# The last layer's matrix prepared inside the diffusion loop, and recurrent turns that open with the preceding turn's tanh and output

## The chip, the cores and the metric

The kernel runs on one core of one Trainium2 chip. The metric is the device time of one execution in microseconds (us); several runs are made and their median is given. A profile was taken of one execution. The engines are TensorE (PE, with its weight loads as PEld), VectorE (DVE), ScalarE (ACT), GpSimd (POOL) and SyncE (SP, which issues most DMAs). They run side by side, each through its own queue in order, and wait for each other on semaphores.

## The reference

`x` holds 16 batches of 512 nodes with 128 features, `adj` is 512 x 512. Four graph layers follow each other, each on the normalized and rectified `x`, each added to `x`:

```python
h = jnp.maximum(_layernorm(x, axis=-1), 0.0)
x = x + _L0_gnn_ref(h, adj, ...)      # normalized adjacency, two dense layers with batch norms
h = jnp.maximum(_layernorm(x, axis=-1), 0.0)
x = x + _L1_gnn_ref(h, adj, ...)      # two graph convolutions, then LSTMs over windows of 1, 2, 3 and 4 nodes
h = jnp.maximum(_layernorm(x, axis=-1), 0.0)
x = x + _L2_gnn_ref(h, adj, ...)      # eight Euler steps of a diffusion
h = jnp.maximum(_layernorm(x, axis=-1), 0.0)
x = x + _L3_gnn_ref(h, adj, adj, ...) # three convolutions with the matrix adj * adj and W1, W2, W3
```

One step of an LSTM, of which the last output of a window replaces the node:

```python
g = x_t @ Wih.T + h @ Whh.T + bias
i, f, gg, o = jnp.split(g, 4, axis=-1)
c = jax.nn.sigmoid(f) * c + jax.nn.sigmoid(i) * jnp.tanh(gg)
h = jax.nn.sigmoid(o) * jnp.tanh(c)
```

## The kernel before

All operands of matmuls are float32 values split in two rounded parts, `hi` and `lo` (`sb2`); `products` (lines 54 to 58) makes three matmuls of each product, hi by hi, hi by lo and lo by hi, so the lines 56, 57 and 58 carry nearly all of PE's work. ScalarE usually copies a result out of a PSUM bank as `hi`, and VectorE subtracts it from the bank to give `lo`. `aggregate` (lines 223 to 227) is one batch times a 512 x 512 matrix: 12 matmuls of 512 columns. There are eight PSUM banks. The program is a chain of stages, each a block with its own semaphores; at a boundary all engines meet and the semaphores of the stage are cleared (lines 75 to 84). The order on each engine is written out by hand.

**The recurrent stage** (lines 1005 to 1278). `spans` are the skips p = 1 to 4; a turn is p time steps for two streams s = 0 and 1, in the order (t0, s0), (t0, s1), (t1, s0) and so on. p = 2 has four turns, p = 3 four (with 340 columns), p = 4 two. The gates of stream s lie in the banks 4s to 4s + 3. A step's gates are I, G, O at t = 0 and F, I, G, O later. PE (lines 1133 to 1160) makes the input products of each gate, and for O at t = 0 first waits until the stream's old output has been made from that bank (`s_hf`, line 1149); for O at t > 0 it waits for the split of the step before (`s_h`, line 1147). ScalarE (lines 1179 to 1188) applies the gates' functions (line 1172) and the cell's tanh (line 1177). At the first step of a turn with p > 1 it takes all three gates first and then the tanh of the step before, which is the preceding turn's last step of stream 1. VectorE (lines 1226 to 1241) makes the new cell (lines 1203 to 1210), the output (line 1216) and its split (lines 1221 and 1223); at the first step of a turn the new cell comes ahead of the preceding output.

**The diffusion stage** (lines 1288 to 1614). PE transposes the recurrent result H batch by batch (`h_turn`, line 1338; four transposes each, in three banks), and VectorE adds it to `x` (`add_x`). Between them PE makes the second and third power of the diffusion matrix P in eight tiles (`power_tile`, four banks). Then come quads of four batches: `y` makes a batch's transpose and its products with P and P squared, `w` combines them (36 matmuls of 384 columns), and two rounds of the cubed matrix (`apply_cube`, four tiles of 12 matmuls each) go over the whole quad, on Z and then on Z1 (lines 1390 to 1410). VectorE adds the first round to the second part of w (line 1546), ScalarE makes Z1's hi (line 1462), VectorE its lo (line 1549), and after the second round VectorE adds into `x` (line 1555). In the last quad there is no next `y` to lie between the rounds. `adj` is overwritten by P earlier and is loaded again at the start of this stage (line 1329). GpSimd splits the norms (`ln_split`) and adds the residual (line 1489).

**The preparation stage** (lines 1618 to 1673). VectorE and GpSimd square `adj`, PE transposes it (16 transposes, line 1645), ScalarE and VectorE split it into `WqT`; the three weights are loaded and split.

**The last layer** (lines 1676 to 1958). It begins with the aggregates `u1(0, 0)` and `u1(0, 1)` of the first pair of batches, whose norm the diffusion stage has made, and with the norm of the second pair (`ln_stats`, `ln_std`, `ln_rstd`, `ln_apply`, and `ln_split` on GpSimd). PE then takes `h1(0, 0)`, `h1(0, 1)` and `u1(1, 0)`, and goes on pair by pair.

Of the kernel before, what the change touches and what calls it, by code (L numbers as in the profile page):

```python
# [3 lines left out]
def graph_stack_kernel(nc, d):  # L4
# [20 lines left out]
    P = 128  # L25
# [34 lines left out]
    with ExitStack() as top:  # L60
# [8 lines left out]
        windows = [sorted(nc.free_semaphores)[38 * n:38 * (n + 1)] for n in range(4)]  # L69
# [919 lines left out]
        PT = sb2(l2, "PT", [P, NT, N], side="right")  # L989
        chain = sb(l2, "chain", [P, (STEPS + 1) * 3 * D], side="right")  # L990
# [8 lines left out]
        def F_and_R(i):  # L999
            return C[:, STEPS - i, 0:2]  # L1000

# [3 lines left out]
        with stage() as c:  # L1005
# [95 lines left out]
            def _(pe):  # L1101
# [95 lines left out]
            def _(dve):  # L1197
# [28 lines left out]
                def turn(w, i):  # L1226
                    for n, (t, s) in enumerate(w.steps):
# [54 lines left out]

        P2T = sb2(l2, "P2T", [P, NT, N])
        P3T = sb2(l2, "P3T", [P, NT, N])
# [3 lines left out]
        with stage() as c:  # L1288
# [16 lines left out]
            s_adj = sem(c, "adj_loaded_again")  # L1305
            s_y = sem(c, "l2_y_done")
# [14 lines left out]
            H_BANKS = (0, 3, 6)  # L1321
            POW_BANKS = (1, 2, 4, 5)
# [4 lines left out]
            @block.sync  # L1327
            def _(sp):
                sp.dma_start(adj[:], d["adj"].rearrange("(t p) n -> p t n", p=P)).then_inc(s_adj, 16)
                sp.wait_ge(s_adj, 16)  # L1330

            @block.tensor
            def _(pe):
                def h_turn(b):
                    if b >= len(H_BANKS):
                        pe.wait_ge(s_hx, b - len(H_BANKS) + 1)
                    for t in range(NT):
                        last = nc.tensor.transpose(bank[H_BANKS[b % len(H_BANKS)]][:, t * P:(t + 1) * P], H[:, b, t * P:(t + 1) * P], ident[:])
                    last.then_inc(s_ht, 1)

                def power_tile(n):
                    if n >= NT:
                        pe.wait_ge(s_powlo, max(NT, n - len(POW_BANKS) + 1))
# [46 lines left out]
                def quad(g, more):  # L1390
# [21 lines left out]
                h_turn(0)  # L1412
                h_turn(1)
                for n in range(2 * NT):
# [7 lines left out]
                pe.wait_ge(s_powlo, 2 * NT - 2)  # L1422
# [553 lines left out]
```

## Time and profile before

| | |
|---|---|
| time, median of three runs | 1243.81 us (1242.18 to 1244.7) |
| profiled execution | 1242.77 us, its span 1240.7 us |
| PE busy | 1166.7 us, 94% of the span |
| PEld, DVE, ACT, POOL busy | 975.1, 692.5, 571.2, 338.0 us |
| mean granted clock of TensorE | 0.977 of full |

The span runs from the first to the last instruction of the profiled execution; all times below are counted from its start. A row of the timeline has the start and the duration in us, the engine, the line of the kernel, the operation, output and inputs by the names of the program, the shape and how many instructions it stands for; in brackets stands the idle time of the engine before it and what ended it. PE's records overlap, since the matmuls are pipelined. PEclk is the clock that TensorE was granted, as a share of full speed; it has two levels, 0.50 (1.2 GHz) and 1.00 (2.4 GHz).

### The profile page before, as it was taken

How to read it: one execution, taken by the hardware profiler on the slowest of the kernel's cores; microseconds unless marked ns; L12 is line 12 of the kernel's file. 1: busy time of each engine (PE TensorE's matmuls, PEld its weight loads, DVE VectorE, ACT ScalarE, POOL GpSimd, SP SyncE). 2: the span in 40 equal slices, each digit the busy share in tenths (PEclk: the TensorE clock that was granted, in tenths of full speed). 3: DMA queues.
4: the chain of work that ended last, by engine and by line, in shares of the span. 5: the costliest groups of instructions: out<-in, count | busy, mean ns of one | idle time of the engine just before them, and what ended most of it. 6: DMA issues, size and time to landing. Idle time of an engine off the chain costs nothing. (4 is left out here: it accounts for less than half of the span.)

```text
span 1240.7 us, 16556 instructions
## 1 busy us (share of the span) xinstructions
PE 1166.7 (94%) x5524; PEld 975.1 (79%) x5524; DVE 692.5 (56%) x1576; ACT 571.2 (46%) x1071; POOL 338.0 (27%) x372
## 2 busy tenths in 40 slices
PE   5898789998999999989999999998699999999998
PEld 4684468877777998778888989887588888888886
DVE  6775767756766777766644534544444334343332
ACT  4787655547876766651321222311153244244231
POOL 1340022268649995401220222211011001001000
PEclk9898999999999999989999999998799999999999
DMA  9000000000000000000000000000000100100101
GB/s 259 30 1 0 0 1 0 1 1 1 1 1 1 1 1 1 1 35 1 1 1 0 0 0 0 0 1 1 30 1 1 34 0 0 34 0 0 34 1 34
DMA packets 15804, 15.75 MB, mean 13 GB/s; under 512 B 1117, under 2 KB 10890, under 8 KB 15754
## 3 DMA queue, kind: packets, MB, share of 16 engines
q1 hardware_dynamic: 14520, 14.70, 3.9%
q8 instruction: 29, 0.48, 0.2%
q10 hardware_dynamic: 1234, 0.40, 0.1%
q14 instruction: 21, 0.17, 0.0%
HBM read 10.90 MB, written 4.19 MB: 12 GB/s over the span
## 5 line engine op out<-in xcount | busy, mean ns | idle before, releaser
L174 POOL CAST HN_hi<-XN 128x512 fp32r<-128x512 f32 x61 | 37.3, 611 | 681.2 <-ACT XN L166 511.7
L1172 ACT ACTIVATE bank<-bank,lstm_bias 128x512 f32<-128x512 f32 (+1 forms) x180 | 108.3, 611 | 48.4 <-PE bank L58 47.1
L166 ACT ACTIVATE XN<-X,shift,rstd 128x128 f32 (+1 forms) x256 | 104.9, 483 | 4.3 <-DVE shift L158 4.3
L56 PE MATMUL bank<-lstm_x_hi,WihT_hi 128*128 128x512 f32 (+1 forms) x252 | 95.5, 379 | 9.3 <-DVE H L1216 5.3
L57 PE MATMUL bank<-lstm_x_lo,WihT_hi 128*128 128x512 f32 (+1 forms) x252 | 93.2, 370 | 0.0
L58 PE MATMUL bank<-lstm_x_hi,WihT_lo 128*128 128x512 f32 (+1 forms) x252 | 93.0, 369 | 0.0
L1063 POOL TENSOR_TENSOR lstm_x_lo<-H,lstm_x_hi 128x512 fp32r<-128x512 f32 (+1 forms) x72 | 90.7, 1259 | 5.8
L176 POOL TENSOR_TENSOR HN_lo<-XN,HN_hi 128x512 fp32r<-128x512 f32 x61 | 78.9, 1293 | 4.9
L1061 POOL CAST lstm_x_hi<-H 128x512 fp32r<-128x512 f32 (+1 forms) x72 | 53.1, 737 | 56.4 <-PE bank L58 45.3
L1899 DVE SCALAR_TENSOR_TENSOR H_lo<-bank,H_hi 128x512 fp32r<-128x512 f32 x64 | 44.3, 692 | 42.8 <-ACT H_hi L1825 42.7
L1519 DVE TENSOR_TENSOR H<-bank,bias_w 128x384 f32<-128x384 f32 x64 | 35.7, 558 | 57.7 <-PE bank L58 57.7
L58 PE MATMUL bank<-Ms_hi,Y_lo 128*128 128x384 f32 x192 | 64.7, 337 | 0.0
L56 PE MATMUL bank<-Ms_hi,Y_hi 128*128 128x384 f32 x192 | 64.6, 337 | 0.0
L57 PE MATMUL bank<-Ms_lo,Y_hi 128*128 128x384 f32 x192 | 64.6, 337 | 0.0
L56 PEld LDWEIGHTS bank<-lstm_x_hi,WihT_hi 128*128 128x128 f32 x252 | 47.7, 189 | 21.1 <-issue 6.8
L1442 ACT ACTIVATE Z_hi<-H 128x512 fp32r<-128x512 f32 x16 | 10.1, 632 | 113.7 <-DVE H L1519 113.7
L56 PE MATMUL bank<-Z_hi,P3T_hi 128*128 128x512 f32 x128 | 52.5, 410 | 5.1 <-DVE Z_lo L1524 2.9
L1825 ACT ACTIVATE H_hi<-bank 128x512 fp32r<-128x512 f32 x64 | 38.2, 596 | 40.3 <-PE bank L58 39.6
L1177 ACT ACTIVATE lstm_tanh<-lstm_cell 128x512 f32<-128x512 f32 (+1 forms) x72 | 40.8, 582 | 29.1 <-DVE lstm_cell L1210 20.7
L139 DVE BATCH_NORM_STATS2 stats<-X 128x6 f32 (+1 forms) x256 | 52.4, 280 | 2.8 <-PEq L80 1.5
L58 PEld LDWEIGHTS bank<-lstm_x_hi,WihT_lo 128*128 128x128 f32 x252 | 47.7, 189 | 7.6
L57 PEld LDWEIGHTS bank<-lstm_x_lo,WihT_hi 128*128 128x128 f32 x252 | 47.8, 190 | 6.6
(309 smaller groups left out, 3308.2 us busy)
## 6 DMA issues: line engine op xcount, KB each, us to landing
out_dram<-X SPq DMA_DIRECT2D x16, 256.0 KB, 2.3
adj<-adj_dram SPq DMA_DIRECT2D x2, 1024.0 KB, 7.7
H<-adj_dram SPq DMA_DIRECT2D x1, 1024.0 KB, 6.2
w2f<-L_gnn_W_dram SPq DMA_DIRECT2D x1, 512.0 KB, 4.0
w3f<-L_gnn_W_dram SPq DMA_DIRECT2D x1, 256.0 KB, 4.3
w1n<-L_gnn_W_dram ACTq DMA_DIRECT2D x1, 128.0 KB
w2n<-L_gnn_W_dram ACTq DMA_DIRECT2D x1, 128.0 KB
wgn<-L_gnn_Wg_dram ACTq DMA_DIRECT2D x2, 64.0 KB
```

The costliest lines, as they stand in the source:

```text
L56: nc.tensor.matmul(out, w[0], m[0], start=first, stop=False)
L57: nc.tensor.matmul(out, w[0], m[1], start=False, stop=False)
L58: return nc.tensor.matmul(out, w[1], m[0], start=False, stop=last)
L139: last = nc.vector.bn_stats(stats[:, s, t], X[:, bass.ds(2 * of + s, 1), t].rearrange("p a f -> p (a f)"))
L166: last = nc.scalar.activation(XN[s][:, t], X[:, bass.ds(2 * of + s, 1), t].rearrange("p a f -> p (a f)"), ACT.Relu, bias=shift[:, s, t:t + ...
L176: eng.tensor_tensor(HN[s][1][:], XN[s][:], as_f32(HN[s][0][:]), ALU.subtract).then_inc(ln.ready[s], 1)
L1061: nc.gpsimd.tensor_copy(hi, x).then_inc(s_xhi[s], 1)
L1063: nc.gpsimd.tensor_tensor(lo, x, as_f32(hi), ALU.subtract).then_inc(s_x[s], 1)
L1172: nc.scalar.activation(out[:, 0:w.CC], bank[4 * s + g][:, 0:w.CC], ACT.Tanh if g == G_ else ACT.Sigmoid, bias=lstm_bias[:, 4 * (w.p - 1) + ...
L1177: nc.scalar.activation(th[s][:, 0:w.CC], cell[s][:, 0:w.CC], ACT.Tanh).then_inc(s_th[s], 1)
L1825: nc.scalar.activation(H2[s][0][:, o], bank[4 * s + H2BANK[o]][:], ACT.Relu).then_inc(s_h2hi, 1)
L1899: nc.vector.scalar_tensor_tensor(out=H2[s][1][:, o], in0=bank[4 * s + H2BANK[o]][:], scalar=0.0, in1=as_f32(H2[s][0][:, o]), op0=ALU.max, ...
```

## The change

Two things are changed together.

In the recurrent stage a turn with p > 1 opens with gate I of the new step, then the preceding turn's tanh, then gates G and O on ScalarE; VectorE makes the preceding turn's output ahead of the new cell.

The preparation stage is gone. Its steps are placed in the diffusion stage: GpSimd squares `adj` in place, behind its third `ln_split`; in the last quad PE transposes the squared matrix between the last `w` and the first cube round, ScalarE and VectorE split it tile by tile among their work for Z1, and PE makes the last layer's first aggregate between the two cube rounds. The weights are loaded behind the last `y` and split by ScalarE and GpSimd at the end. `WqT` takes the place of P, the weights that of P squared. The last layer then begins with `u1(0, 1)`; the copy of the first aggregate out of its bank comes first on ScalarE and VectorE, ahead of the second pair's norm. Besides, the transposes of the first four batches of H are made at the end of the recurrent stage, H uses four banks and the powers three, and there are three windows of 50 semaphores in place of four of 38.

```diff
@@ recurrent stage
+                pe.wait_ge(s_hf[0], spans[-1].done(spans[-1].ITERS - 1, SKIPS - 1) + 1)
+                for b in range(H_EARLY):
+                    for t in range(NT):
+                        nc.tensor.transpose(bank[b][:, t * P:(t + 1) * P], H[:, b, t * P:(t + 1) * P], ident[:])
...
-                        early = (1 if w.p == 1 else 3 if s == 0 else 0) if t == 0 else 0
+                        early = 1 if t == 0 and (w.p == 1 or s == 0) else 0
...
+                            new_h(*step_before)
                             new_cell(w, i, t, s)
-                            new_h(*step_before)
@@ diffusion stage
+        WqT_lo, at = placed("WqT_lo", [P, NT, N], PT_at)
+        WqT_hi, at = placed("WqT_hi", [P, NT, N], at)
...
-            H_BANKS = (0, 3, 6)
-            POW_BANKS = (1, 2, 4, 5)
+            POW_BANKS = (4, 5, 6)
...
                 sp.dma_start(adj[:], d["adj"].rearrange("(t p) n -> p t n", p=P)).then_inc(s_adj, 16)
+                sp.wait_ge(s_y, KB * B)
+                sp.dma_start(W_raw[0][:], d["L3_gnn_W1"]).then_inc(s_w3, 16)
+                sp.dma_start(W_raw[1][:], d["L3_gnn_W2"].rearrange("(t p) n -> p t n", p=P)).then_inc(s_w3, 16)
+                sp.dma_start(W_raw[2][:], d["L3_gnn_W3"].rearrange("(t p) n -> p t n", p=P)).then_inc(s_w3, 16)
...
                     if more:
                         y(2 * g + 2, 0)
+                    else:
+                        pe.wait_ge(s_sq, NT)
+                        pe.wait_ge(s_ylo, KB * B)
+                        for u in range(NT):
+                            for t in range(NT):
+                                last = nc.tensor.transpose(bank[u][:, t * P:(t + 1) * P], adj[:, t, u * P:(u + 1) * P], ident[:])
+                            last.then_inc(s_T, 1)
                     pe.wait_ge(s_z, 4 * g + 4)
...
+                    else:
+                        pe.wait_ge(ln.ready[0], PAIRS + 2)
+                        pe.wait_ge(s_Tlo, NT)
+                        aggregate(bank[0][:], HN[0], WqT)
                     pe.wait_ge(s_z1, NT * g + NT)
...
-                h_turn(0)
-                h_turn(1)
+                pe.sem_inc(s_ht, H_EARLY)
                 for n in range(2 * NT):
                     if n == NT:
                         p2_sums()
                     power_tile(n)
-                    if n < 2 * NT - 1:
-                        h_turn(2 * n + 2)
-                        h_turn(2 * n + 3)
+                    for b in range(H_EARLY + 2 * n, min(H_EARLY + 2 * n + 2, B)):
+                        h_turn(b)
@@ ScalarE, quad
                     for t in range(NT):
+                        if not more:
+                            act.wait_ge(s_T, t + 1)
+                            nc.scalar.activation(WqT[0][:, t], bank[t][:], ACT.Copy).then_inc(s_Thi, 1)
                         act.wait_ge(s_t1, NT * g + t + 1)
                         nc.scalar.activation(Z1[0][:, :, t], WF[:, 1, :, t], ACT.Copy).then_inc(s_z1hi, 1)
+                    if not more:
+                        act.wait_ge(s_w3, 48)
+                        for raw, (hi, lo) in zip(W_raw, W_split):
+                            nc.scalar.activation(hi[:], raw[:], ACT.Copy).then_inc(s_w3hi, 1)
@@ GpSimd
                 ln_split(pool, ln, 0, 1, s_y, KB)
+                pool.wait_ge(s_adj, 16)
+                for t in range(NT):
+                    nc.gpsimd.tensor_tensor(adj[:, t], adj[:, t], adj[:, t], ALU.mult).then_inc(s_sq, 1)
                 with pool.Fori(0, QUADS - 1) as g:
                     quad(g, True)
                 quad(QUADS - 1, False)
+                for k, (raw, (hi, lo)) in enumerate(zip(W_raw, W_split)):
+                    pool.wait_ge(s_w3hi, k + 1)
+                    nc.gpsimd.tensor_tensor(lo[:], raw[:], as_f32(hi[:]), ALU.subtract)
@@ VectorE, quad: behind the add of tile t (line 1546)
+                        if not more:
+                            dve.wait_ge(s_Thi, t + 1)
+                            nc.vector.tensor_tensor(WqT[1][:, t], bank[t][:], as_f32(WqT[0][:, t]), ALU.subtract).then_inc(s_Tlo, 1)
@@ last layer: PE, ScalarE, VectorE
-                u1(0, 0)
+                pe.sem_inc(s_u1, 1)
                 u1(0, 1)
                 h1(0, 0)
...
                 ln_taken(act, ln)
+                u1_hi(0, 0)
                 ln_std(act, ln, 1)
                 ln_apply(act, ln, 0, 1)
-                u1_hi(0, 0)
+                u1_hi(0, 1)
                 ln_apply(act, ln, 1, 1)
-                u1_hi(0, 1)
                 h1_hi(0, 0)
...
                 ln_taken(dve, ln)
+                u1_lo(0, 0)
                 ln_stats(dve, ln, 1)
                 ln_rstd(dve, ln, 1)
-                u1_lo(0, 0)
                 u1_lo(0, 1)
```

The lines 1618 to 1673 of the kernel before are deleted. `H_EARLY` is 4.

## Rows read from the trace of the kernel before

**Rows 1.** By line, PE, 331 to 512 us: name xcount | busy, mean ns | idle before

```profile
...
L56 PE MATMUL bank<-lstm_x_hi,WihT_hi 128*128 128x512 f32 (+1 forms) x176 | 63.6, 361 | 7.4 <-DVE H L1216 4.7 <-ACT bank L1172 2.5 <-DVE lstm_cell L1210 0.2
...
```

**Rows 2.** Stretches: length, busy (instructions) of PE, PEld, DVE, ACT, POOL, PEclk, DMA, GB/s

```profile
...
327.00:546.00 219.00, 211.41 (x1047) 180.15 (x1047) 155.94 (x259) 148.61 (x263) 139.93 (x160) 1.00 0.00 1
549.52:554.77 5.25, 5.25 (x17) 4.49 (x18) 3.57 (x18) 2.42 (x2) 0.00 (x0) 0.50 0.58 206
852.61:858.56 5.95, 5.95 (x14) 4.71 (x15) 0.42 (x1) 0.00 (x0) 0.00 (x0) 0.50 0.00 0
868.80:872.21 3.41, 3.41 (x8) 2.73 (x9) 0.00 (x0) 0.00 (x0) 0.00 (x0) 0.50 0.00 0
885.87:889.28 3.41, 3.24 (x16) 2.84 (x14) 1.74 (x3) 1.92 (x4) 0.00 (x0) 0.50 0.37 120
889.28:892.69 3.41, 0.00 (x0) 0.00 (x0) 2.17 (x4) 2.23 (x4) 0.00 (x0) 1.00 0.00 0
```

**Rows 3.** Timeline, PE, opening of the diffusion stage

```profile
...
549.52 1.94 PE L1338 MATMUL bank<-ident,H 128*128 128x128 f32 x8 [3.57 <-PEq L80]
551.11 0.78 PE L56 MATMUL bank<-PT_hi,Z_hi 128*128 128x512 f32 x1
...
555.67 1.03 PE L1338 MATMUL bank<-ident,H 128*128 128x128 f32 x8
...
```

**Rows 4.** Waits of PE, 546 to 900 us: in all, times, longest

```profile
...
PE bank L56 <- DVE Z_lo L1524: 2.9, 1, 2.9
PE bank L56 <- DVE Z_lo L1549: 2.2, 1, 2.2
...
```

**Rows 5.** Timeline, all engines, preparation stage and opening of the last layer

```profile
...
881.82 0.69 DVE L1555 TENSOR_TENSOR X<-bank,H 128x512 f32<-128x512 f32 x1 [2.12 <-PE bank L58]
...
883.21 1.22 POOL L1651 TENSOR_TENSOR A<-adj 128x512 f32<-128x512 f32 x1 [31.20 <-POOLq L80]
...
893.02 0.69 DVE L1673 TENSOR_TENSOR W3s_lo<-w3f,W3s_hi 128x512 fp32r<-128x512 f32 x1
...
894.34 0.79 PE L56 MATMUL bank<-WqT_hi,HN_hi 128*128 128x512 f32 x1 [5.23 <-POOLq L202]
894.47 1.65 DVE L139 BATCH_NORM_STATS2 stats<-X 128x6 f32<-128x128 f32 x8 [0.76 <-PEq L80]
...
899.79 0.60 ACT L1809 ACTIVATE U_hi<-bank 128x512 fp32r<-128x512 f32 x1 [0.31 <-PE bank L58]
...
900.64 1.29 POOL L176 TENSOR_TENSOR HN_lo<-XN,HN_hi 128x512 fp32r<-128x512 f32 x1
...
905.45 0.40 PE L56 MATMUL bank<-WqT_hi,HN_hi 128*128 128x512 f32 x1
...
```

**Rows 6.** Timeline, all engines, opening of the third turn of skip 2

```profile
...
361.04 1.36 ACT L1172 ACTIVATE bank<-bank,lstm_bias 128x512 f32<-128x512 f32 x2
...
361.80 0.69 DVE L1210 TENSOR_TENSOR lstm_cell<-bank,lstm_cell 128x512 f32<-128x512 f32 x1
...
363.73 1.14 ACT L1177 ACTIVATE lstm_tanh<-lstm_cell 128x512 f32<-128x512 f32 x2
...
364.38 0.69 DVE L1216 TENSOR_TENSOR H<-bank,lstm_tanh 128x512 f32<-128x512 f32 x1 [0.53 <-ACT lstm_tanh L1177]
...
365.22 0.47 PE L56 MATMUL bank<-lstm_x_hi,WihT_hi 128*128 128x512 f32 x1 [0.71 <-DVE H L1216]
...
366.44 0.69 DVE L1223 TENSOR_TENSOR lstm_hs_lo<-bank,lstm_hs_hi 128x512 fp32r<-128x512 f32 x1
...
368.10 0.40 PE L56 MATMUL bank<-lstm_x_hi,WihT_hi 128*128 128x512 f32 x1
...
```

**Rows 7.** Timeline, VectorE, opening of the second turn of skip 3

```profile
...
413.27 0.51 DVE L1210 TENSOR_TENSOR lstm_cell<-bank,lstm_cell 128x340 f32<-128x340 f32 x1
...
414.93 0.63 DVE L1216 TENSOR_TENSOR H<-bank,lstm_tanh 128x340 f32<-128x340 f32 x1 [0.33 <-ACT lstm_tanh L1177]
...
416.56 0.51 DVE L1223 TENSOR_TENSOR lstm_hs_lo<-bank,lstm_hs_hi 128x340 fp32r<-128x340 f32 x1
...
```

More of the change, by code:

```diff
@@ L68, in graph_stack_kernel @@
         in_stage = []
-        windows = [sorted(nc.free_semaphores)[38 * n:38 * (n + 1)] for n in range(4)]
+        windows = [sorted(nc.free_semaphores)[50 * n:50 * (n + 1)] for n in range(3)]
         def sem(ctx, name):
@@ L1281, in graph_stack_kernel, with placed @@
         lstm.close()
+        P2T_at = nc.sbuf_base
         P2T = sb2(l2, "P2T", [P, NT, N])
+        def placed(name, shape, at, dt=f32r):
+            n = 4 * int(np.prod(shape[1:]))
+            return nc.alloc_sbuf_tensor_at(name, shape, dt, offset=at), at + n
+        WqT_lo, at = placed("WqT_lo", [P, NT, N], PT_at)
+        WqT_hi, at = placed("WqT_hi", [P, NT, N], at)
+        WqT = (WqT_hi, WqT_lo)
+        W_raw, W_split, at = [], [], P2T_at
+        for name, shape in (("W1s", [P, H3A * P]), ("W2s", [P, H3A, H3B * P]), ("W3s", [P, H3B, D])):
+            hi, at = placed(name + "_hi", shape, at)
+            W_raw.append(placed(name + "_raw", shape, at, f32)[0])
+            lo, at = placed(name + "_lo", shape, at)
+            W_split.append((hi, lo))
+        W1s, W2s, W3s = W_split
+        assert at <= P2T_at + 4 * 2 * NT * N
         P3T = sb2(l2, "P3T", [P, NT, N])
@@ L1305, in graph_stack_kernel @@
             s_adj = sem(c, "adj_loaded_again")
+            s_w3 = sem(c, "l3_weights_loaded")
+            s_w3hi = sem(c, "l3_weights_hi_ready")
+            s_sq = sem(c, "l3_adj_squared")
+            s_T = sem(c, "l3_matrix_transposed")
+            s_Thi = sem(c, "l3_matrix_hi_ready")
+            s_Tlo = sem(c, "l3_matrix_lo_ready")
             s_y = sem(c, "l2_y_done")
@@ L1320, in graph_stack_kernel, with h_bank @@
             block = c.enter_context(nc.Block())
-            H_BANKS = (0, 3, 6)
-            POW_BANKS = (1, 2, 4, 5)
+            POW_BANKS = (4, 5, 6)
+            def h_bank(b):
+                return bank[b % H_EARLY]
             def power(n):
@@ L1334, in h_turn @@
                 def h_turn(b):
-                    if b >= len(H_BANKS):
-                        pe.wait_ge(s_hx, b - len(H_BANKS) + 1)
+                    pe.wait_ge(s_hx, b - H_EARLY + 1)
                     for t in range(NT):
-                        last = nc.tensor.transpose(bank[H_BANKS[b % len(H_BANKS)]][:, t * P:(t + 1) * P], H[:, b, t * P:(t + 1) * P], ident[:])
+                        last = nc.tensor.transpose(h_bank(b)[:, t * P:(t + 1) * P], H[:, b, t * P:(t + 1) * P], ident[:])
                     last.then_inc(s_ht, 1)
                 def power_tile(n):
-                    if n >= NT:
-                        pe.wait_ge(s_powlo, max(NT, n - len(POW_BANKS) + 1))
+                    if n >= len(POW_BANKS):
+                        pe.wait_ge(s_powlo, max(NT if n >= NT else 0, n - len(POW_BANKS) + 1))
                     rhs = PT if n < NT else P2T
@@ L1560, in add_x @@
                     xb = X[:, b].rearrange("p t f -> p (t f)")
-                    nc.vector.tensor_tensor(xb, bank[H_BANKS[b % len(H_BANKS)]][:], xb, ALU.add).then_inc(s_hx, 1)
+                    nc.vector.tensor_tensor(xb, h_bank(b)[:], xb, ALU.add).then_inc(s_hx, 1)
                 def power_lo(n):
@@ L1602, in _ @@
                     power_lo(n)
-                    if n < 2 * NT - 1:
-                        add_x(2 * n + 2)
-                        add_x(2 * n + 3)
+                    for b in range(H_EARLY + 2 * n, min(H_EARLY + 2 * n + 2, B)):
+                        add_x(b)
                     bias_parts(n)
@@ L1676, in graph_stack_kernel @@
+        sb(top, "l3_weights_kept", [P, 2 * NT * N])
+        l3 = top.enter_context(ExitStack())
+        H2 = [sb2(l3, f"H2_{s}", [P, H3B, N], side="right") for s in range(2)]
+        S3 = sb2(l3, "S3", [P, 4, NT, D], side="right")
+        sb(l3, "l3_matrix_kept", [P, 2 * NT * N], side="right")
+        assert nc.sbuf_top == PT_at
         with stage() as c:
```

59 lines of the change are left out of this document (5 added, 54 removed).

## Prediction

> **What bounds the kernel now.** I looked first at who held TensorE (PE) up, then at the granted clock by stretches, then at the places that the change touches in order of time. PE sets the end: a microsecond that goes must come from a place where PE stands still or runs at the lower clock level. Five such places are touched. (1) The openings of the recurrent turns of skips 2 to 4: ten of them, at which PE's input matmuls wait 7.4 us in all [rows 1]. (2) The opening of the diffusion stage, where PE comes 3.57 us late and then works for 5.25 us at clock 0.50, the 1.2 GHz level [rows 2, 3]. (3) The end of the diffusion stage: 2.9 us of waiting before the last quad's first cube round, then 5.95 us at 0.50; 2.2 us before the second round, then 3.41 us at 0.50 [rows 2, 4]. (4) The preparation stage: from the end of the last diffusion add (881.82 + 0.69 = 882.51) to the last layer's first matmul at 894.34, 11.83 us [rows 5]. (5) The last layer's opening, from there to the second pair's first aggregate at 905.45 [rows 5].
>
> **Recurrent turns.** At an opening ScalarE now does gate I of the new step, the old turn's tanh, then gates G and O; VectorE does the old output, then the new cell. Before, tanh and output came last. One opening of skip 2 [rows 6]: the old cell is done at 362.49, but its tanh starts at 363.73, its output ends at 365.07, and PE goes on at 365.22. PE's records are 0.40 long and start 0.24 apart (12 from 365.22 to 368.10), so the stall is 0.71 + 0.16 = 0.87 us. In the new order the tanh starts at 362.53, when gate I (the second of the pair that ends at 362.40) and the cell are done; it takes 0.62 (two in 1.14, overlapping), the output 0.69: PE is released at 363.88 + 0.15 = 364.03, before it asks (364.35). The stall goes. What is late next is stream 0: its gate G comes behind the tanh (to 363.74), its cell behind the old output (to 364.49), then tanh, output and the two split steps end at 367.33, against 366.44 + 0.69 = 367.13 before. PE asks for this split at 368.10 - 0.87 = 367.23 and gets it at 367.47. So 0.87 goes and 0.24 to 0.35 comes: net 0.6. At skip 3 the matmuls are shorter, so less covers the chain [rows 7]: old cell done 413.78, tanh and output to 414.97, stream 0's cell to 415.34, its split to 417.49 against 417.07 before; PE saves 0.6 at the first wait and stands 0.6 at the second: net 0. By the same steps the four openings of skip 2 give 2.4, the four of skip 3 -0.3 (the first of them loses that), the two of skip 4 1.4: **3.5 us**. Bounds: 7.4 + 10 x 0.16 = 9.0 if all goes; 0 if every stall only moves.
>
> **Diffusion opening.** The first 16 transposes of H move behind PE's last recurrent matmul; they wait only for stream 0's last output, long done, and the last tanh and output of stream 1 cover them. With them go from this stage 8 at the low clock (549.52 to 551.11: 1.6) and 8 at the high one (0.11 each, as in the 1.03 row: 0.9) [rows 3]: 2.5. A matmul is 0.43 at the low level (14 in 5.95, 8 in 3.41 [rows 2]) and 0.24 at the high one, so a low stretch costs 0.45 of itself; the rest of this one (to 554.77, 3.66) costs 1.65. The gap before it shrinks from 3.57 to 3.57 - 16 x 0.11 = 1.8. Gaps of 2.2 and more were followed by 0.50 [rows 2, 4]; the recurrent stage with its stalls of 0.9 stayed at 1.00 [rows 2]. Between them I take half: 0.8. **3.3 us** (2.5 to 4.2). Three banks in place of four for the powers cost nothing: a tile reuses the bank of three tiles before, drained long ago; otherwise one drain, 1.3, per tile.
>
> **Diffusion loop, start.** GpSimd squares the matrix here, four times 1.22 [rows 5], after waiting for the matrix's load. Queued behind is the split of the second pair's second batch, which PE needs three blocks later (two w of 36 matmuls and a y of 28). The 4.9 us are covered; uncovered they are 4.9.
>
> **Diffusion end.** PE gets 16 transposes (1.8 at the high clock) in its 2.9 us wait; what they wait for, the last Y split and the squares, is past. In 885.87 to 889.28 PE did nothing but 16 transposes, and the next stretch was granted 1.00 [rows 2]: so I expect the clock to hold, and 0.45 x 5.95 = 2.65 come back. The Trainium skill says otherwise ("TensorE: Matmul & The Clock Gate", Part 4: PE-mode transpose): for transposes the full clock does not engage. By that the cube round would stay low and the sum would be 2.65 smaller; the trace, with 1.00 granted behind those 16, does not agree. ScalarE and VectorE get one copy and one subtraction per column tile (0.60 and 0.69), ahead of Z1's own; a cube tile lasts 12 x 0.24 = 2.8, which covers them, and only the last subtraction lies before the added aggregate. This starts 1.45 after the last cube tile, where the wait was 2.2, and takes 2.8: PE comes 2.1 later to the second round and saves 0.45 x 3.41 = 1.55 there [rows 2, 4]: -0.55 (to -2.1 if the clock falls all the same). Weights: 1,792 columns, about 2.1 on ScalarE and 4.3 on GpSimd at the 512-column durations [rows 5], beside PE's last 60 matmuls (14 us); uncovered 6.4. Their loads go out behind the last Y block, ahead of 120 matmuls of w and cube; the old stage had load and all else inside 11.8. **2.1 us** (0 to 2.6).
>
> **Stage removed.** 11.83, less one boundary as the kernel has it from 893.02 + 0.69 = 893.71 to 894.34 (0.63) [rows 5]: **11.2 us**.
>
> **Last layer's opening.** PE's first aggregate is gone, but the second pair's norm still starts here. From PE's start S (894.34): VectorE first drains U (0.60 + 0.69), so the statistics start 1.1 later than 894.47, and the split that ended at 901.93 = S + 7.6 comes at S + 8.4 (GpSimd then waited 0.3 for PE, no longer). ScalarE reaches the second U copy only behind the norm's first four applies; U is split at S + 7.6, h1 takes 1.5, and the second pair's aggregate starts at S + 9.1 against 905.45 = S + 11.1: 2.0. But PE has 4.2 us of work for those first 7.6: it stands 3.4 us, the clock will fall, and a low stretch as in [rows 2] costs 1.5 to 2.7: say 2.1. **-0.1 us** (-1 to 2).
>
> **Sum.** 3.5 + 3.3 + 2.1 + 11.2 - 0.1 = 20.0. The profiled execution took 1242.77 around its span of 1240.7; its own time gives 1222.8, the median of the runs shown (1243.81) 1223.8. I take **1223 us**.
>
> **Rivals.** (a) The recurrent stalls only move, at every skip: 3.5 less, 1226.5. For it: stream 0's chain is late by 0.24 to 0.6 at nearly every opening. Against: at skips 2 and 4 this is less than what goes. Chance 0.15. (b) The gaps of 1.8, 1.45 and 3.4 us bring the clock down for the longer time: 0.8 + 1.55 + 0.6, 1226. Against: the two shorter ones lie below every gap that [rows 4] shows ahead of 0.50. Chance 0.13. (c) Transposes don't hold the clock, and the first cube round stays at 0.50: 2.65 less, 1225.7. Against: the 1.00 behind 885.87 to 889.28. Chance 0.04. That is the skill's rule named above. (d) The recurrent stalls go entirely, because stream 0's chain fits under PE's matmuls after all: 9.0 in place of 3.5, 1217.5. Against: skip 3. Chance 0.10. (e) Only the removed stage counts, all other gains being given back in new waits: 1232. Chance 0.06. (f) Slower: in the recurrent stage, at 1.00 from 327 to 546 [rows 2], two stalls per opening in place of one bring the clock down. Price 1.5 to 2.7 each; from eight openings at 2.7 it outweighs the 20.0, and ten at 2.7 give 1250. Against: the longer single stalls never did it. Chance 0.02. The forecast itself, 1220 to 1226, has 0.50.
>
> **Range.** 1217 to 1229: it holds the forecast and (a) to (d) with the bounds of their parts. A measurement tells 0.2% (2.5 us) from no change; all cases but (f) are faster by more, and 0.02 is left for a gain that vanishes: faster 0.96, same 0.02, slower 0.02.
>
> **What would show it.** 16 transposes behind the recurrent stage's last matmul, before the boundary; the first power tile at 0.24 or 0.43 spacing; at the openings PE's wait for the old output gone or shorter, and a new one for stream 0's split, longest at skip 3; last diffusion add and last layer 0.7 us apart; PE idle some 3.4 us in the last layer's first 8. Wrong would be: cube rounds at 0.43 spacing behind the transposes, GpSimd's weight split ending after the last add, a stage start that waits for a load, or an aggregate in the last layer that starts before S + 9.

## The result, and the profile after

The changed kernel takes **1229.33 us** (median of four runs, 1228.3 to 1230.23) against 1244.26 for the kernel before beside it: a ratio of 0.988 (95% interval 0.986 to 0.990), 14.9 us less. Forecast were 1223 and a range of 1217 to 1229. The profiled execution took 1228.3 us, its span is 1226.2.

Four of the five places came within 0.6 us of the forecast, the fifth 1.0 us better. Stretches of the kernel after, with the columns of [rows 2]:

```profile
...
327.00:543.00 216.00, 212.63 (x1049) 180.28 (x1050) 154.58 (x259) 147.89 (x262) 140.13 (x160) 1.00 0.00 1
548.01:551.42 3.41, 3.41 (x11) 2.63 (x10) 3.03 (x19) 1.62 (x3) 0.00 (x0) 0.50 0.78 282
844.00:850.00 6.00, 4.82 (x25) 3.85 (x24) 2.79 (x4) 1.04 (x3) 1.16 (x1) 1.00 0.00 0
857.00:863.00 6.00, 4.59 (x20) 3.75 (x21) 1.96 (x3) 2.41 (x4) 4.28 (x3) 1.00 0.01 3
...
882.52:885.93 3.41, 3.41 (x13) 2.83 (x12) 2.48 (x4) 1.63 (x4) 1.74 (x2) 0.50 0.00 0
1210.20:1213.61 3.41, 3.41 (x10) 2.63 (x9) 0.00 (x0) 0.00 (x0) 0.00 (x0) 0.50 0.00 0
...
```

The recurrent stage stays at 1.00. Both cube rounds at the end of the diffusion stage run at 1.00, where [rows 2] has 5.95 and 3.41 us at 0.50. New is the last row: a low stretch at the end of the last layer.

PE's waits from 546 to 900 us (in all, times, longest), as in [rows 4]:

```profile
...
PE bank L56 <- DVE U_lo L1890: 2.5, 1, 2.5
PE bank L56 <- PEq L80: 2.0, 1, 2.0
PE bank L56 <- POOLq L202: 1.7, 1, 1.7
PE bank L56 <- DVE WqT_lo L1607: 1.5, 1, 1.5
PE bank L56 <- DVE Z_lo L1581: 1.2, 1, 1.2
...
```

The two waits of 2.9 and 2.2 us before the cube rounds are down to 1.2 and (behind the added aggregate, which itself waits 1.5 for `WqT_lo`) to nothing. The boundary into the last layer and its opening (timeline, all engines), as in [rows 5]:

```profile
...
872.74 0.69 DVE L1615 TENSOR_TENSOR X<-bank,H 128x512 f32<-128x512 f32 x1 [2.12 <-PE bank L58]
...
874.40 0.50 PE L56 MATMUL bank<-WqT_hi,HN_hi 128*128 128x512 f32 x1 [1.70 <-POOLq L202]
...
881.44 0.39 PE L56 MATMUL bank<-W1s_hi,U_hi 128*128 128x256 f32 x1 [2.52 <-DVE U_lo L1890]
...
883.31 0.63 PE L56 MATMUL bank<-WqT_hi,HN_hi 128*128 128x512 f32 x1
...
```

From the last diffusion add (ended 873.43) to the last layer 0.97 us pass in place of the 11.83 of [rows 5]. The second pair's aggregate starts at S + 8.9, with S = 874.40; the forecast was S + 9.1, and a start before S + 9 was named as a sign of being wrong. `h1`, ahead of it, starts at S + 7.0, sooner than the forecast S + 7.6, and takes 1.9 us in place of 1.5, since the row 882.52 above is at 0.50.

To see where time went I subtracted, matmul by matmul in their order, PE's start times of the kernel after from those of the kernel before. How far the kernel after is ahead, and what each part added:

| part | forecast | measured | ahead at its end |
|---|---|---|---|
| recurrent turns | 3.5 | 2.9 | 2.95 |
| diffusion opening | 3.3 | 3.9 | 6.85 |
| diffusion end | 2.1 | 2.2 | 9.07 |
| stage removed | 11.2 | 10.9 | 19.94 |
| last layer's opening | -0.1 | 0.9 | 20.83 |
| rest of the last layer, to its last quad | 0 | **-4.4** | 16.39 |
| its last 40 us | 0 | **-1.9** | 14.5 |

At the first `u2` of the last layer the kernel after is 20.8 us ahead, where the sum said 20.0. Then it falls back steadily, 1.25 us per quad, though the last layer's instructions are the same. Of the 1.9 in the last 40 us, 0.3 are still this steady loss; 1.6 come at the low stretch at 1210.20, behind a gap of 1.41 us that the kernel before has too, without 0.50 behind it. Rows of PE from both kernels: the first matmul of `u2` for a pair of batches and the first of `h2` behind it, 48 matmuls later; then the first of `s3` and the first transpose behind it, 24 matmuls later. Before:

```profile
...
1028.95 0.40 PE L56 MATMUL bank<-WqT_hi,GH_hi 128*128 128x512 f32 x1
...
1039.85 0.39 PE L56 MATMUL bank<-U_hi,W2s_hi 128*128 128x512 f32 x1
...
1050.73 0.39 PE L56 MATMUL bank<-H_hi,W3s_hi 128*128 128x512 f32 x1
...
1056.18 0.38 PE L1756 MATMUL bank<-ident,S3T 128*128 128x128 f32 x2
...
```

After:

```profile
...
1009.99 0.39 PE L56 MATMUL bank<-WqT_hi,GH_hi 128*128 128x512 f32 x1
...
1021.23 0.39 PE L56 MATMUL bank<-U_hi,W2s_hi 128*128 128x512 f32 x1
...
1032.12 0.40 PE L56 MATMUL bank<-H_hi,W3s_hi 128*128 128x512 f32 x1
...
1037.74 0.38 PE L1763 MATMUL bank<-ident,S3T 128*128 128x128 f32 x2
...
```

48 matmuls take 10.90 us before and 11.24 after (227 and 234 ns each), 24 take 5.45 and 5.62. `h2` between them keeps its 10.88 (1039.85 to 1050.73) and 10.89. The shape, the clock (1.00) and the neighbours are the same. What differs: the change moved `WqT` and `H2`, the operands that stream through PE (the moving operands) in `u2` and `s3`, to the upper end of the on-chip memory. The other operand of a matmul, its weights (128 columns, the PEld records), is `GH` in `u2` and `W3s` in `s3`. By the programs' allocation `WqT_hi` starts at byte 72000 of each partition before and at 172000 after, the first `GH_hi` at 110912 and 96576: modulo 256 these are 64 and 64 before, 224 and 64 after. In the whole last layer 384 + 192 matmuls at 7.1 ns more and some 170 aggregates' matmuls at 4.2 more make 4.8 us; the table has 4.4.

### The profile page after: what moved, and what is told of

Its sections match the earlier page's. It is cut to its first block and busy times, and to the rows that moved or that the text cites. A ratio compares the mean times of both kernels' runs of the same rounds, so it can differ in the third digit from the quotient of the medians.

```text
span 1226.2 us, 16548 instructions
## 1 busy us (share of the span) xinstructions
PE 1164.1 (95%) x5524; PEld 968.3 (79%) x5524; DVE 685.1 (56%) x1570; ACT 570.1 (46%) x1071; POOL 345.9 (28%) x378
## 3 DMA queue, kind: packets, MB, share of 16 engines
HBM read 10.90 MB, written 4.19 MB: 12 GB/s over the span
## 5 line engine op out<-in xcount | busy, mean ns | idle before, releaser
L1486 ACT ACTIVATE Z_hi<-H 128x512 fp32r<-128x512 f32 x16 | 10.1, 632 | 113.6 <-DVE H L1576 113.6
L57 PE MATMUL bank<-lstm_hs_lo,WhhT_hi 128*128 128x512 f32 (+1 forms) x144 | 51.8, 359 | 0.0
```

The lines of the kernel that those rows point to most:

```text
L57: nc.tensor.matmul(out, w[0], m[1], start=False, stop=False)
```

## The experiments

All times are medians; the kernel before stood beside each group of runs at 1243.2 to 1244.4.

| kernel | us | ratio to before, 95% interval |
|---|---|---|
| after, again | 1229.58 | 0.987 to 0.990 |
| e1_wqt_aligned | 1226.78 | 0.986 to 0.989 |
| e2_wqt_shifted | 1249.45 | 1.003 to 1.006 |
| e4_aligned | 1223.12 | 0.982 to 0.984 |
| e5_same_phase | 1214.42 | 0.975 to 0.978 |
| e6_half_phase (one run) | 1226.1 | |
| e11_before_same_phase | 1233.41 | 0.990 to 0.993 |
| e3_turns_alone | 1236.35 | 0.993 to 0.996 |
| e9_tanh_alone | 1243.41 | 0.999 to 1.000 |
| e10_output_alone | 1248.58 | 1.003 to 1.006 |
| e7_rest_alone, and again | 1228.35, 1228.26 | 0.986 to 0.989 |
| e12_same_phase_old_turns | 1216.93 | 0.978 to 0.982 |
| e14_skip3_as_before | 1213.62 | 0.975 to 0.978 |
| e15_no_early_turns | 1217.45 | 0.978 to 0.981 |
| e16_aggregate_back | 1213.13 | 0.974 to 0.977 |
| e17_gap_filled | 1229.83 | 0.987 to 0.990 |
| e18_all_together | 1215.61 | 0.976 to 0.978 |

### Where the moving operand lies

The first theory was the start address of the moving operand alone. `WqT` moved by 32 bytes, on the kernel after and on the kernel before (the paddings also move some buffers by 64 bytes: on the kernel after `chain` and one of the two buffers of Y, on the kernel before all that lies behind `WqT`):

```diff
-        PT_at = nc.sbuf_top
+        sb(l2, "shift_r", [P, 16], side="right")
+        PT_at = nc.sbuf_top + 32
...
-        sb(l3, "l3_matrix_kept", [P, 2 * NT * N], side="right")
+        sb(l3, "l3_matrix_kept", [P, 2 * NT * N + 8], side="right")
```

> The kernel after, with WqT alone placed 32 bytes lower (its two parts start at 163776 and 171968 in each partition, multiples of 64, in place of 163808 and 172000); H2 stays where the change put it, off a multiple of 64. Start theory (a matmul whose moving operand runs over 512 columns and starts off a multiple of 64 bytes takes 234 ns, otherwise 227): the matmuls that read WqT in the last layer go back to 227 ns, those that read H2 stay at 234; (384 x 7 + 184 x 5 ns) = 3.6 us less than the kernel after. Region theory (WqT is slow because it lies at the upper end of the memory): 234 ns stays, no change. Neighbour theory (slow because another engine works beside it): no change.

```diff
+        sb(top, "shift_0", [P, 8])
         WqT = sb2(top, "WqT", [P, NT, N])
+        sb(top, "shift_1", [P, 8])
```

> The kernel before, with WqT alone 32 bytes higher (72032 and 80224; all behind it 64 bytes higher). Start theory: the last layer's matmuls that read WqT go from 227 to 234 ns, 384 x 7 ns and some 0.7 us from the aggregates: 3.4 us slower than the kernel before, H2's matmuls stay at 227. Region theory: no change, since WqT stays at the lower end.

`u2` in e1_wqt_aligned, then in e2_wqt_shifted (first row of `u2`, first of `h2`):

```profile
...
1006.97 0.39 PE L56 MATMUL bank<-WqT_hi,GH_hi 128*128 128x512 f32 x1
...
1018.13 0.39 PE L56 MATMUL bank<-U_hi,W2s_hi 128*128 128x512 f32 x1
...
```

```profile
...
1031.43 0.40 PE L56 MATMUL bank<-WqT_hi,GH_hi 128*128 128x512 f32 x1
...
1042.63 0.40 PE L56 MATMUL bank<-U_hi,W2s_hi 128*128 128x512 f32 x1
...
```

32 bytes are enough to slow `u2` on the kernel before, from 227 to 233 ns (11.20 us for 48), so neither the region nor another engine beside it is needed for it: e2 is 5.3 us slower (in its trace 3.9 from 900 to 1200 us, where 3.4 were expected, and the rest behind the last gap, in the clock). But e1 did not get back to 227: 11.16 us for 48 is 232.5. And in both kernels the final sums, where `S3` streams and `WqT` gives the weights, went from 227 to 233, though `S3` had not been touched in e1 (in e2 it moved by 64 bytes). The 48 matmuls of one such block, from the first of them to the first of `h1` behind it, before and then in e1:

```profile
...
1061.65 0.50 PE L56 MATMUL bank<-S_hi,WqT_hi 128*128 128x512 f32 x1 [0.23 <-DVE S_lo L1904]
...
1072.68 0.28 PE L56 MATMUL bank<-W1s_hi,U_hi 128*128 128x256 f32 x1
...
```

```profile
...
1040.17 0.50 PE L56 MATMUL bank<-S_hi,WqT_hi 128*128 128x512 f32 x1 [0.22 <-DVE S_lo L1912]
...
1051.47 0.28 PE L56 MATMUL bank<-W1s_hi,U_hi 128*128 128x256 f32 x1
...
```

11.03 us and 11.30. So it is not the moving operand's address alone. In the last layer e1 gains nothing on the kernel after (3.1 us ahead at 890, 2.8 at 1190 us). Its 2.6 us come from elsewhere: in its profile, 4.1 us shorter, 1.5 each from full clock behind the gaps at the last layer's opening and end, and 1.0 in the diffusion stage, where the `w` matmuls of 384 columns go from 175.3 to 173.7 ns with the moved buffer of Y.

e4 put all moving operands on multiples of 64 bytes, with paddings:

```diff
+        sb(top, "align_right", [P, 8], side="right")
         H = sb(l2, "H", [P, B, N], side="right")
...
+        sb(l0a, "align_aht", [P, 8])
         AhT = sb2(l0a, "AhT", [P, NT, N])
...
             d_col = sb(c, "d_col", [P, 1])
+            sb(c, "align_lstm", [P, 8])
```

> The kernel after with three paddings of 32 bytes, so that every moving operand of 512 columns (PT, WqT, H2, S3, AhT, the first layer's AG, the recurrent stage's x and h) starts at a multiple of 64 bytes; not an instruction differs. Start theory: all of them at 227 ns; last layer 3.6 + 192 x 7 ns = 4.9 us, PT and AhT and AG 470 x 7 ns = 3.3, recurrent stage some 750 x 5 ns = 3.7 as far as PE sets its pace there: 9 to 12 us less than the kernel after. Region theory: no change.

6.2 us less than the kernel after, where the start theory wanted 9 to 12. `u2` stayed at 232.5 ns, `s3` at 233; the first layer's and the recurrent stage's matmuls went from 233 to about 229. The second theory is the **difference**: how far the moving operand and the weights of the same matmul start apart, modulo a power of two. Sorted in that way (mean spacing of matmuls of 512 columns at full clock, bytes modulo 256), the runs so far say:

| difference | ns | seen in |
|---|---|---|
| 0 | 227 | last layer before; `h2` and final sums before and after |
| 32 or 224 | 233 | AhT, AG, lstm_x before; WqT in e2; final sums in e1, e2 |
| 64 | 229 | AhT, AG, lstm_x in e4 |
| 128 | 232 to 233 | WqT in e1; WqT, H2, PT in e4 |
| 160 | 234 | WqT, H2 after; PT before and after |

e5 has the paddings of e4 with 40, 56 and 120 words in place of 8, so that every pair agrees. e6 leaves the kernel after as it is but for `WqT` (difference 0) and `H2` (256 bytes off):

```diff
-        PT_at = nc.sbuf_top
+        PT_at = nc.sbuf_top - 672
+        sb(l2, "phase_r", [P, 256], side="right")
...
+        sb(l3, "phase_H2", [P, 104], side="right")
         H2 = [sb2(l3, f"H2_{s}", [P, H3B, N], side="right") for s in range(2)]
+        sb(l3, "phase_S3", [P, 64], side="right")
```

> The kernel after with three paddings (160, 224 and 480 bytes) so that every moving operand of 512 columns and the weights it is multiplied with start at the same address modulo 512; not an instruction differs. Theory of the difference (a matmul takes 227 ns where its moving operand and its weights start at the same address modulo 512, 230 to 235 where they don't): PT, AhT, AG, WqT, H2 and the recurrent stage's operands all at 227; last layer 384 x 7 + 184 x 6 + 192 x 7 ns = 5.1 us, AhT, AG and PT some 470 x 6.5 ns = 3.1, recurrent stage up to some 750 x 5 ns = 3.7: 8 to 12 us less than the kernel after, 1218 to 1221. Theory that only multiples of 64 count: no better than e4_aligned (1223.1), spacings of 229 to 235.

> The kernel after with WqT placed at the same address modulo 512 as the weights it is multiplied with in the last layer, and H2 at 256 bytes from that; all else as in the kernel after. If the difference counts modulo 512: WqT's matmuls at 227 ns, H2's at 230 to 235. If it counts modulo 256: both at 227. If only the distance in memory counts: both stay at 234.

`u2` in e5, then `s3` in e6:

```profile
...
1000.34 0.40 PE L56 MATMUL bank<-WqT_hi,GH_hi 128*128 128x512 f32 x1
...
1011.25 0.39 PE L56 MATMUL bank<-U_hi,W2s_hi 128*128 128x512 f32 x1
...
```

```profile
...
1034.18 0.39 PE L56 MATMUL bank<-H_hi,W3s_hi 128*128 128x512 f32 x1
...
1039.63 0.38 PE L1766 MATMUL bank<-ident,S3T 128*128 128x128 f32 x2
...
```

10.91 us for 48, at `WqT`'s place at the upper end: 227 ns. And 5.45 for 24 with 256 bytes between: the difference counts modulo 256. A smaller power of two is out, since 128 gave 232.5. (e6's single time holds 10 us at 0.50 in the diffusion opening, so only its spacings are used.) e5 is **15 us faster than the kernel after**, without an instruction changed, where 8 to 12 were forecast. Not all of it is spacing: in the traces, 14.1 us apart, 3.1 lie where the kernel after has its two low stretches of the last layer and e5 has none, and 1.3 go the other way at the diffusion opening. Some 12 are left for the placement. Only PT's matmuls keep some of it (230 in place of 234).

Then the same paddings on the kernel before, which need not help its last layer:

> The kernel before with the paddings of e5_same_phase. Its last layer's operands already agree modulo 512, so only the stages ahead of it gain: e5_same_phase gained 14.9 on the kernel after, 5.1 of it in the last layer by the sum, 4 of 15 by its trace from 916 to 1187; so 1244.2 - 10 = 1234 (1233 to 1236). The change on equal placement is then e5_same_phase less this one: some 20 us, what the prediction's sum said (20.0).

11.0 less than the kernel before, and in its last layer neither gain nor loss (9.5 us ahead at its start, 9.3 at its end). So on equal placement the change is worth 1233.4 - 1214.4 = **19.0 us**, against 20.0 in the sum, and in the last layer the lead stays from 19.3 at 911 us to 19.3 at 1213. The placement is the cause of the 4.4 us lost there, the greater part of the miss. That 19.0 comes so near 20.0 is partly luck: between these two traces the diffusion opening gives 1.7 and not 3.3, the last layer's opening 2.7 and not -0.1, because the low stretches of the clock fell elsewhere; the turns give 2.3, the diffusion end 2.4, the removed stage 10.7, and 0.5 is lost ahead of all that.

### The recurrent turns

The new order alone on the kernel before, and each half of it alone:

```diff
-                        early = (1 if w.p == 1 else 3 if s == 0 else 0) if t == 0 else 0
+                        early = 1 if t == 0 and (w.p == 1 or s == 0) else 0
...
+                            new_h(*step_before)
                             new_cell(w, i, t, s)
-                            new_h(*step_before)
```

> The kernel before with the new order at the openings of the recurrent turns and nothing else of the change. Prediction: 3.5 us less. The trace of the kernel after puts PE 2.95 us ahead at the stage's end, so 2.9 to 3.0 less by it. Theory that the stalls only move: no change. Theory that they go entirely: 9.0 less.

e9 has the first pair of lines, e10 the second.

> The kernel before with ScalarE's part of the new opening alone (the old tanh behind the first gate), VectorE's order as before. In the rows of the third turn of skip 2: gate G then ends at 363.74, the new cell at 364.43, the old output at 365.12 in place of 365.07: PE's stall stays, and stream 0's cell comes later. 0 to 3 us slower than the kernel before. Theory that the tanh alone makes the gain: 3 or more faster.

> The kernel before with VectorE's part of the new opening alone (the old output ahead of the new cell), ScalarE's order as before. The output still waits for the tanh that ends at 364.4 in the rows of the third turn of skip 2, and the new cell waits behind it: cell at 365.8, some 1.4 later, a new stall of up to 0.9 at each of ten openings: 5 to 10 us slower than the kernel before. Theory that the output's place alone makes the gain: 3 or more faster.

PE's input matmuls from 331 to 512 us, the columns of [rows 1], in e3, e9, e10 and after:

```profile
...
L56 PE MATMUL bank<-lstm_x_hi,WihT_hi 128*128 128x512 f32 (+1 forms) x180 | 65.6, 364 | 2.9 <-DVE lstm_hs_lo L1223 2.3 <-DVE lstm_cell L1210 0.2 <-DVE H L1216 0.2
...
```

```profile
...
L56 PE MATMUL bank<-lstm_x_hi,WihT_hi 128*128 128x512 f32 (+1 forms) x175 | 63.1, 360 | 7.2 <-DVE H L1216 7.0 <-DVE lstm_cell L1210 0.2
...
```

```profile
...
L56 PE MATMUL bank<-lstm_x_hi,WihT_hi 128*128 128x340 f32 (+1 forms) x172 | 62.6, 364 | 10.1 <-DVE H L1216 6.0 <-DVE lstm_hs_lo L1223 3.9 <-DVE lstm_cell L1210 0.2
...
```

```profile
...
L56 PE MATMUL bank<-lstm_x_hi,WihT_hi 128*128 128x512 f32 (+1 forms) x180 | 65.7, 365 | 3.3 <-DVE lstm_hs_lo L1230 2.6 <-DVE lstm_cell L1217 0.2 <-DVE H L1223 0.2
...
```

The two halves only work together. With the tanh alone PE still waits 7.2 us, 7.0 of it for the old output ([rows 1]: 7.4, of which 4.7); with the output alone it waits for the output and for stream 0's split, 10.1 in all, and the kernel is 4.4 us slower. With both, 7.4 us shrink to 2.9 or 3.3, and what is left is the wait that the prediction named, for `lstm_hs_lo`.

e3 takes 7.8 us off the kernel before, more than the 2.9 that PE gains in the stage. Its profile shows part of the rest behind the stage, in the clock: 2.4 us at the diffusion opening, where [rows 2] has 5.25 us at 0.50 behind a gap of 3.57, and 1.1 at the diffusion end, behind gaps as long as before. With 0.8 lost ahead of the stage the two profiled executions are only 5.5 us apart; the profiled one was granted 0.975 of full clock, the least of its five (0.975 to 0.981), and where the others gained more was not recorded.

Taken out of the change, the turns seem worth nothing:

> The kernel after with the order of the kernel before at the openings of the recurrent turns. By the traces' 2.87 us in the recurrent stage alone: 1229.3 + 2.9 = 1232.2. By the 7.8 us that e3_turns_alone gained, if the two parts simply add: 1237. If the rest takes over what the turns gained behind their stage (the clock at the diffusion stage's opening and end): 1232 to 1233.

> The kernel after once more, unchanged, beside the others: 1229.3 again if its first time was typical, 1225.5 if e7_rest_alone (1228.35) is to be 2.9 slower as the recurrent stage's rows say. Its second profile shows whether the low clock stretches lie at the same places as in the first.

> e7_rest_alone once more, unchanged. If its 1228.35 was a matter of where the low stretches of the clock fell in four executions: 1230 to 1233 this time, 2.9 above the kernel after at equal luck. If the turns are worth nothing beside the rest on the change's own placement: 1228 to 1229 again.

1228.3 twice without the turns, 1229.3 and 1229.6 with them. Yet between their profiles PE gains 2.8 us in the stage. Both kernels have the same three gaps behind it (1.96 us at the diffusion opening, 2.52 in the last layer's opening, 1.41 at its end). What followed them, from the end of each gap on, in the profiles of after, after_again and rest_alone_again (the granted clock is the third number from the end):

```profile
...
546.72:580.72 34.00, 34.00 (x184) 28.85 (x185) 22.76 (x53) 10.55 (x19) 3.79 (x4) 0.95 0.10 32
881.44:888.44 7.00, 7.00 (x29) 5.96 (x30) 2.69 (x5) 3.31 (x7) 2.77 (x3) 0.76 0.00 0
1209.50:1215.50 6.00, 6.00 (x19) 4.80 (x20) 0.69 (x1) 0.00 (x0) 0.00 (x0) 0.72 0.00 0
...
```

```profile
...
549.05:583.05 34.00, 34.00 (x168) 29.01 (x169) 19.66 (x47) 9.85 (x18) 3.80 (x4) 0.85 0.11 32
886.88:893.88 7.00, 7.00 (x29) 5.89 (x30) 2.68 (x5) 3.28 (x7) 2.75 (x3) 0.76 0.00 0
1214.91:1220.91 6.00, 6.00 (x26) 4.99 (x27) 0.91 (x2) 0.00 (x0) 0.00 (x0) 1.00 0.15 44
...
```

```profile
...
551.09:585.09 34.00, 33.95 (x184) 28.89 (x185) 22.86 (x53) 10.38 (x19) 3.81 (x4) 0.95 0.10 32
885.66:892.66 7.00, 6.95 (x36) 5.91 (x37) 4.19 (x11) 3.33 (x8) 2.83 (x3) 1.00 0.00 0
1212.12:1218.12 6.00, 5.95 (x26) 4.95 (x27) 0.87 (x2) 0.00 (x0) 0.00 (x0) 1.00 0.15 44
...
```

With the turns 0.76 follows the gap of 2.5 us in both profiles, without them 1.00; from rest_alone_again to after_again 3.3 us of the lead go at the diffusion opening and 1.55 at the last layer's. So the turns' gain is spent on low stretches behind gaps that were there anyway. The mean clock granted to the eight executions of each kernel points the same way: 0.9814 with the turns, 0.9845 without. That the moment decides, not the length of the gap alone, these rows show; what sets the moment they don't.

e17 filled most of the first gap with work, eight transposes made twice:

```diff
-                for b in range(H_EARLY):
+                for b in (0, 1, *range(H_EARLY)):
```

> The kernel after with 8 of the 16 early transposes of H done twice (0.9 us more work for PE, inside its 1.96 us gap at the end of the recurrent stage; the gap falls to 1.1). In both profiles of the kernel after 0.50 follows that gap, and costs 1.65 and 3.3 us against rest_alone_again's profile. If the gap at its moment is what brings the clock down, and what the turns gained is lost there: 1226 to 1228. If transposes do not count for the clock: 1229.4 as the kernel after. If the transposes delay the boundary: 1230 or more.

The gap fell to 1.09 us and full clock followed it, as wanted. But 0.50 then followed some 18 us later, and again behind the gaps of the last layer: 1229.83, no gain. On equal placement the turns pay 2.5 us by the medians (one of the five times without them, 1215.3, lies among those of e5, and the intervals just touch):

> e5_same_phase with the order of the kernel before at the openings of the recurrent turns. If the turns are worth what PE gains in their stage: 2.9 us slower, 1217.3. If they are worth nothing beside the rest, as e7_rest_alone against the kernel after has it: 1214 to 1215.

### The other terms, on equal placement

Three edits of e5: the old order at skip 3 alone (`early` 3 and the cell ahead of the output where `w.p == 3`), the first 16 transposes of H back in the diffusion stage, and the first aggregate back in the last layer, with ScalarE's and VectorE's order there as before:

> e5_same_phase with skip 3's openings alone in the order of the kernel before. The trace of the kernel after lost 0.3 us at skip 3's openings (the prediction said 0.3), so 0.3 us less than e5_same_phase, 1214.1; no difference that these runs can tell. Theory that skip 3's order matters: 1 or more.

> e5_same_phase with the first 16 transposes of H back at the start of the diffusion stage. The prediction's term for moving them is 3.3 us (2.5 for the transposes, 0.8 for a shorter low stretch): 1217.7. By the trace of the kernel after (3.9 there): 1218.3. If the last tanh and output do not cover them: 1214.4.

```diff
-                    else:
-                        pe.wait_ge(ln.ready[0], PAIRS + 2)
-                        pe.wait_ge(s_Tlo, NT)
-                        aggregate(bank[0][:], HN[0], WqT)
...
-                pe.sem_inc(s_u1, 1)
+                u1(0, 0)
```

> e5_same_phase with the first aggregate back at the opening of the last layer (and ScalarE's and VectorE's order there as before). By the prediction's terms its move costs 0.55 at the diffusion stage's end and 0.1 in the last layer: 0.65 us less than e5_same_phase, 1213.8. If the gap that it leaves before the second cube round brings the clock down: 1 to 2 more than e5_same_phase.

e14 is 0.8 us faster than e5 (0.3 forecast; the kernel after's trace has 0.6 at skip 3's openings); the intervals overlap, so it may be none. Without the early transposes it is 3.0 slower: the term said 3.3. With the aggregate back it is 1.3 faster: the two terms said 0.65. Here too the intervals overlap. The traces have 2.0 gained at the second cube round, at full clock in both, and 1.1 of it lost again at the last layer's opening; so this part of the change seems to cost time, as forecast, but without the 1.55 that the sum had it save in the clock.

> e5_same_phase with skip 3's openings as before, the first aggregate back in the last layer, and the gap filled as in e17_gap_filled. If the three add: 1214.4 - 0.8 - 1.3 - 1 to 2 = 1210.3 to 1211.3; if they share the same low stretches: 1213.

The small gains don't add: 1215.6, no less than e5. Its profile has 3.41 us at 0.50 behind a gap of 2.17 before the second cube round, where e16 with the same gap has none. The lowest median is e16's, 1213.1: 30 us less than the kernel before beside it, 16 less than after. e5 and e14 can't be told from it.

## Why the prediction was wrong, point by point

**The step that failed** is the sum's silence on the last layer behind its opening. The prediction priced what `WqT` and the weights need to be prepared and what the aggregate's move does, and nothing for where they come to lie. It took one spacing, 0.24 us, for all matmuls of 512 columns, and let the last layer follow 20.0 us earlier, unchanged. The lead at its first `u2` was 20.8; 4.4 were lost behind it to the operands' places, and 1.9 in its last 40 us, 1.6 of them where the gap of 1.41 us that the kernel before has too was followed by 0.50. On equal placement nothing is lost behind the opening, and the change gives 19.0.

A sign of it was there to be seen. In the trace of the kernel before, two halves of one `y`, 12 matmuls with PT and then 12 with P2T, same shape and weights, at full clock:

```profile
...
635.92 0.48 PE L56 MATMUL bank<-PT_hi,HN_hi 128*128 128x512 f32 x1
...
638.80 0.39 PE L56 MATMUL bank<-P2T_hi,HN_hi 128*128 128x512 f32 x1
...
641.55 0.39 PE L56 MATMUL bank<-Z_hi,P3T_hi 128*128 128x512 f32 x1
...
```

2.88 us and 2.75. Of this difference some 0.09 are the start of the block (0.32 us from its first matmul to the second), so one pair shows little; over all such blocks of the stage the spacings are 234 and 229 ns. `WqT` was to take the place of the slower of the two.

**Recurrent turns**: 3.5 forecast, 2.9 in the stage. The mechanism is the one told, and so is the new wait. One opening after, timeline, the third turn of skip 2:

```profile
...
360.67 0.69 DVE L1217 TENSOR_TENSOR lstm_cell<-bank,lstm_cell 128x512 f32<-128x512 f32 x1
...
361.39 0.63 ACT L1184 ACTIVATE lstm_tanh<-lstm_cell 128x512 f32<-128x512 f32 x1
362.06 0.69 DVE L1223 TENSOR_TENSOR H<-bank,lstm_tanh 128x512 f32<-128x512 f32 x1 [0.70 <-ACT lstm_tanh L1184]
...
365.50 0.69 DVE L1230 TENSOR_TENSOR lstm_hs_lo<-bank,lstm_hs_hi 128x512 fp32r<-128x512 f32 x1
...
```

The tanh starts 0.03 us behind the old cell's end (360.67 + 0.69), as forecast, the output ends at 362.75, 1.39 behind the cell, as forecast, and the split at 366.19 (4.83 behind it; 4.84 forecast). Skip 3 lost 0.6, where 0.3 was said: 0.3 at its first opening, as said, and 0.1 at each of the three others, which the sum had at nothing. Skips 2 and 4 gave 2.2 and 1.3 (2.4 and 1.4 forecast). Rival (a) (the stalls only move) and (d) (they go entirely) are out for the stage. That the 2.9 don't appear in the time of the whole change was not forecast.

**Diffusion opening**: 3.3 forecast, 3.9 by the trace, 3.0 by e15. The gap is 1.96, not 1.8, and one row at 0.50 follows. Rival (b), a longer low time, comes true here in some executions: after_again has 0.85 in the 34 us where after has 0.95.

**Diffusion end**: 2.1 forecast, 2.2 measured. The transposes held the clock: 844.00 to 850.00 is at 1.00 behind them. In all 14 profiles of kernels with the transposes there the first cube round runs at 1.00, in all six without them it meets 0.50. Rival (c) and the rule of the Trainium skill behind it ("TensorE: Matmul & The Clock Gate", Part 4: PE-mode transpose) are refuted here. The gap before the added aggregate is 1.47 us (1.45 forecast), and the second round stays at 1.00.

**Stage removed**: 10.9 for 11.2; the boundary took 0.97 in place of 0.63. **Last layer's opening**: 0.9 for -0.1; PE stood 2.52 and not 3.4 us, and one row at 0.50 followed: inside the bounds told.

**Rivals and range.** None of the six named the placement; (e), 1232, lies 2.7 us from the time but for another reason, since the other gains were measured, and (f) did not show, with 1.00 from 327 to 543. The range ended 0.3 us below the time: it took in the bounds of the terms that were priced, and none for what was not.

## What to carry to other kernels

A change that moves a matmul's operand to another place in the on-chip memory can change the time of every matmul that reads it, here by 3% at 512 columns: compare, before pricing such a move, the start of the moving operand with that of its weights modulo 256 bytes, and look in the trace for one shape at two spacings. A padding of some words costs no instruction and was worth 11 us on the kernel before and 15 on the kernel after (some 12 of them the spacing, the rest the clock), as much as the whole change. Gains at different places don't add where PE's gaps are long enough to bring the clock down: measure them together.

## What the hardware showed beyond the expected

A matmul of 128 x 512 at full clock took 227 ns where its two operands start at the same address modulo 256, and 229, 232.5, 233 and 234 at differences of 64, 128, 32 and 160 bytes. It depends on both operands: `WqT` moved by 32 bytes also slowed the sums in which it gives the weights and `S3`, untouched, streams. The final sums stayed at 227 when both were moved alike. Matmuls of 340 columns in the recurrent stage did not gain: 153 ns at a difference of 32 bytes (before) and 154 at 0 (e5).

The Trainium skill ("SBUF — State Buffer", SBUF: two separate sides) says that among the engines' ports only the pair shared by VectorE and GpSimd causes contention, and that PE never waits for anyone. The 227 and 234 ns of these rows do not agree with that if the weights of the next matmul, which are loaded while this one streams (in the kernel after a load at 874.51, between the matmuls at 874.40 and 874.74), count as a second reader; that it is this load that collides was not tried by itself, and stays a guess.

The same gap of PE, 2.5 us in the last layer's opening, was followed by 0.50 in after, after_again, e4, e6 and e17, and by 1.00 in e1, e5, e7, e12, e14, e15 and rest_alone_again: one length of gap, two outcomes.
